# Expert results added into one zeroed row per token, with the gates carried beside the rows

### What does this kernel compute?

```python
xn = _layernorm(x, axis=-1)
s = _L0_attn_ref(xn, Wqkv, Wout)                   # causal attention with rope, then @ Wout.T
# _L0_ffn_ref:
probs = jax.nn.softmax(jnp.einsum('ti,ei->te', xt, gate_w), axis=-1)
expert_weights, expert_indices = jax.lax.top_k(probs, 2)
expert_weights = expert_weights / expert_weights.sum(axis=-1, keepdims=True)
x1 = jax.nn.silu(jnp.einsum('ti,eoi->teo', xt, w1))
x3 = jnp.einsum('ti,eoi->teo', xt, w3)
expert_outs_all = jnp.einsum('teo,eio->tei', x1 * x3, w2)
sel = jnp.take_along_axis(expert_outs_all, expert_indices[:, :, None], axis=1)
ffn = jnp.einsum('tai,ta->ti', sel, expert_weights)
out = x + s * _silu(ffn)
```

### Which lines change?

Each scattered row of `xg_d` grows from 514 to 516 columns of float16, so that the gate of the token for this expert travels behind its number. The copy to `ysb` scales by expert scale times gate, row by row. The second row of a token goes by the same number as the first, and the scatter adds into `y_d` (`compute_op=ALU.add`), which three DMAs fill with zeros during the attention; a scatter starts only when the one of the block before has landed. The half blocks use the halves of the two buffers as four slots with semaphores of their own. The ending reads one row per token and takes silu of it at once; all 16 pairs of tiles of `y_d` have a buffer of their own.

```diff
 # attention: the numbers and the gates
@@ sync
+                if g in ZERO_AT:
+                    sp.wait_ge(zero_set, 1)
+                    at = 1 + ZERO_AT.index(g) * ZEROS * P
+                    nothing = zeros[:, 0:2 * D].bitcast(F32).rearrange("p (o d) -> p o d", o=1).broadcast_to([P, ZEROS, D])
+                    sp.dma_start(y_d[at:at + ZEROS * P, :].rearrange("(n p) d -> p n d", p=P), nothing).then_inc(y_zeroed, 16)
@@ gpsimd
-                    pool.tensor_tensor(xhl_id, xhl_id, ids_step[:], ALU.add).then_inc(ids_moved, 1)
-                    pool.wait_ge(ids_moved, 1)
+                    pool.tensor_copy(xhl_gate, second_gate[:]).then_inc(gates_moved, 1)
+                    pool.wait_ge(gates_moved, 1)
@@ scalar: the exponential of the gates now behind 5 of the 9 sizes
             for m in range(SIZED):
+                if m == EXP_BEHIND:
+                    act.wait_ge(routed, EXP_AT)
+                    act.activation(per_token[:, 5], per_token[:, 4], ACT.Exp, scale=logit_scale[:]).then_inc(exped, 1)
                 size(m)
-            act.wait_ge(routed, EXP_AT)
-            act.activation(per_token[:, 5], per_token[:, 4], ACT.Exp, scale=logit_scale[:]).then_inc(exped, 1)
@@ vector, at the end of the routing
+                dve.wait_ge(exped, 1)
+                link(dve.tensor_scalar(per_token[:, 6], per_token[:, 5], 1.0, None, ALU.add))
+                link(dve.reciprocal(xhl_gate, per_token[:, 6]))
+                link(dve.tensor_tensor(second_gate[:], xhl_gate, per_token[:, 5], ALU.mult))
 # experts_and_ending
@@ sync, half blocks; half_slot(i) gives j = i % 4, b = j % 2, r = j // 2, landed = 16 * (i // 4 + 1)
-                    sp.wait_ge(up_done, 2 * t - 2 if i < 2 else LAST_HALF + i - 1)
-                    sp.wait_ge(ids_taken, t - 1)
+                    sp.wait_ge(up_done, LAST_HALF - 2 + 2 * b if i < HALF_SLOTS else LAST_HALF + i - HALF_SLOTS + 1)
+                    sp.wait_ge(ids_taken, FULL - 1 + b if i < HALF_SLOTS else t - HALF_SLOTS + 1)
-                    sp.dma_start_transpose(xgT[:, u, :, 0:P], xg_d[at:at + P, 0:2 * D]).then_inc(xT_in[u], 16)
+                    sp.dma_start_transpose(xgT[:, b, :, r * P:(r + 1) * P], xg_d[at:at + P, 0:2 * D]).then_inc(half_xT_in[j], 16)
@@ sync, ending
+            for n in range(PAIRS):
+                sp.dma_start(y[:, n], rows(y_d, 1 + 2 * P * n)).then_inc(y_in[n], 16)
+            for n in range(PAIRS):
+                sp.wait_ge(r2_done, n + 1)
+                sp.dma_start(rows(out, 2 * P * n), r2[:, n % OUT_RING]).then_inc(outs[n % OUT_RING], 16)
@@ gpsimd, full blocks
+                    after(pool, y_out[1 - u], (t - 1).halves(32, 32))
                     for r in range(2):
                         pool.indirect_dma_start(out=y_d, out_offset=bass.IndirectOffsetOnAxis(ap=row_of[:, u, r:r + 1], axis=0),
-                                                in_=ysb[:, u, r], in_offset=None).then_inc(y_out[u], 16)
+                                                in_=ysb[:, u, r], in_offset=None, compute_op=ALU.add).then_inc(y_out[u], 16)
@@ gpsimd, half blocks
+                        before, _, _, landed = half_slot(t - FULL - 1)
+                        pool.wait_ge(half_out[before], landed)
...
+                                            in_=ysb[:, b, r], in_offset=None, compute_op=ALU.add).then_inc(half_out[j], 16)
@@ scalar, full blocks
-                    act.activation(ysb[:, u], ps_y[u], ACT.Copy, scale=escale[:, 2:3]).then_inc(y_done, 1)
+                    act.wait_ge(ids_taken, t.times(1, 1))
+                    for r in range(2):
+                        act.activation(ysb[:, u, r], ps_y[u][:, r], ACT.Copy, scale=row_scale[:, u, r:r + 1]).then_inc(y_done, 1)
@@ scalar, ending: the two products by gates[:, 0] per pair are gone
-                act.activation(sg[:, n % 2], f2[:, n % 2], ACT.Silu).then_inc(g_done, 1)
+                act.activation(sg[:, n % 2], y[:, n], ACT.Silu).then_inc(g_done, 1)
@@ vector, full blocks; the same for half blocks
                             after(dve, y_out[b], t.halves(32))
+                            dve.tensor_scalar(row_scale[:, b], row_in[:, b].bitcast(F32)[:, :, 1], escale[:, 2:3], None, ALU.mult).then_inc(ids_seen, 1)
                             dve.scalar_tensor_tensor(out=dump[:], in0=rows, scalar=0.0, in1=spare[:, b], op0=ALU.is_equal, op1=ALU.mult).then_inc(ids_seen, 1)
@@ vector, ending: per pair r1 = s * sg and r2 = r1 + x are left
-                dve.scalar_tensor_tensor(out=f2[:, n % 2, j], in0=y[:, n % Y_RING, 1, j], scalar=gates[:, 1, 2 * n + j:2 * n + j + 1], in1=f1[:, n % 2, j],
-                                         op0=ALU.mult, op1=ALU.add).then_inc(f2_done, 1)
```

More of the change, by code:

```diff
@@ L28 @@
 HELD = 4
-XCOLS = 2 * D + 2
+XCOLS = 2 * D + 4
 AUG_PITCH = H * 4 * HD + 4 * HD
@@ L511 @@
 SCALES = 11
-GATES_AT = 2
+EXP_BEHIND = 5
+ZERO_AT, ZEROS = (11, 12, 13), 12
 SUMS_AT, SCALES_AT = (9, 2), (9, 12)
@@ L516, with attention @@
 STAGE_ROWS = (2, 2, 4)
-ROUTED = 14 + 2 + 26 + 6 + 6
+ROUTED = 14 + 2 + 26 + 6 + 6 + 3
 PADDED = ROUTED + 10
-def attention(nc, psum, qk_d, v_d, o_d, ident, ident_f, masks, pow2, w_all, xg_d, wts, escale, xhl, logits, rank_f, small, gates,
-              slot_of, expert_of, xhl_id, kT, qz, vt, load, probs_all, v_out, qk_out):
+def attention(nc, psum, qk_d, v_d, o_d, ident, ident_f, masks, pow2, w_all, xg_d, wts, escale, xhl, logits, rank_f, small,
+              slot_of, expert_of, xhl_gate, kT, qz, vt, load, probs_all, v_out, qk_out, y_d):
     with ExitStack() as ctx:
@@ L554, in attention @@
         assert 4 * WCOLS + SIZED * 1024 <= E * 2 * WCOLS - NT * XCOLS
-        ids_step = sb("ids_step", [P, NT], I32)
+        second_gate = sb("second_gate", [P, NT], F32)
         halved = sb("halved", [P, 2, 3], I32)
@@ L583, in attention @@
         o_copied, o_turned, den_done, o_done = (sem(n) for n in "o_copied o_turned den_done o_done".split())
-        ones_set, routed, ranked, exped, gated, scattered, ids_moved = (sem(n) for n in "ones_set routed ranked exped gated scattered ids_moved".split())
-        zero_set, zero_out = sem("zero_set"), sem("zero_out")
+        ones_set, routed, ranked, exped, scattered, gates_moved = (sem(n) for n in "ones_set routed ranked exped scattered gates_moved".split())
+        zero_set, zero_out, y_zeroed = sem("zero_set"), sem("zero_out"), sem("y_zeroed")
         w_squared, sq_added, w_joined = (sem(n) for n in "w_squared sq_added w_joined".split())
@@ L644, in _ @@
             store(GROUPS - 1)
+            sp.wait_ge(y_zeroed, 16 * len(ZERO_AT))
             for n in range(3):
@@ L656, in _ @@
             pool.memset(zeros[:], 0.0).then_inc(zero_set, 1)
-            pool.memset(ids_step[:], T).then_inc(zero_set, 1)
             pool.memset(total[:], 0.0).then_inc(w_added, 1)
@@ L665, in _ @@
                     pool.wait_ge(scattered, 16 * NT)
-                    pool.wait_ge(zero_set, 2)
-                    pool.tensor_tensor(xhl_id, xhl_id, ids_step[:], ALU.add).then_inc(ids_moved, 1)
-                    pool.wait_ge(ids_moved, 1)
+                    pool.tensor_copy(xhl_gate, second_gate[:]).then_inc(gates_moved, 1)
+                    pool.wait_ge(gates_moved, 1)
                 for t in range(NT):
-                    pool.indirect_dma_start(out=xg_d, out_offset=bass.IndirectOffsetOnAxis(ap=slot_of[:, k, t:t + 1], axis=0),
-                                            in_=xhl[:, t, :], in_offset=None).then_inc(scattered, 16)
+                    pool.indirect_dma_start(out=xg_d.bitcast(I32), out_offset=bass.IndirectOffsetOnAxis(ap=slot_of[:, k, t:t + 1], axis=0),
+                                            in_=xhl[:, t, :].bitcast(I32), in_offset=None).then_inc(scattered, 16)
             pool.wait_ge(routed, PADDED)
+            pool.wait_ge(zero_set, 1)
             for n in range(PADS):
@@ L851, in scale_weights @@
                     dve.tensor_scalar(w_scale[:], w_scale[:], 2.0 ** 14, None, ALU.mult).then_inc(ew_all, 1)
[L853 to L863, removed]
             taken = [0]
@@ L1002, in _ @@
                 for k in range(NU):
-                    if g == 0 and k % 2 == 0:
-                        make_gates((k - GATES_AT) // 2)
                     if (g, k) == SUMS_AT:
@@ L1171, with experts_and_ending @@
 PAIRS = NT // 2
-Y_RING, S_RING, OUT_RING = 8, 6, 4
+Y_RING, S_RING, OUT_RING = NT // 2, 6, 4
 AHEAD = 5
-def experts_and_ending(nc, psum, w_all, escale, expert_of, xg_d, y_d, spare_rows, x, o_d, woutt, out, ident, ident_f, gates):
+def experts_and_ending(nc, psum, w_all, escale, expert_of, xg_d, y_d, spare_rows, x, o_d, woutt, out, ident, ident_f):
     with ExitStack() as ctx:
@@ L1184, in experts_and_ending @@
         B2 = SLOT_BLOCK
-        row_in = sb("row_in", [P, 2, 2, 2], F16)
+        row_in = sb("row_in", [P, 2, 2, 2], I32)
+        row_scale = sb("row_scale", [P, 2, 2], F32)
         row_of = sb("row_of", [P, 2, 2], I32)
@@ L1200, in experts_and_ending @@
```

(141 more changed lines are left out.)

### Where does the old version spend its time?

How to read it: one execution, slowest core, us unless ns; L and a number is a source line. 1 busy time by engine, 2 the same in 40 slices (tenths; PEclk the granted TensorE clock), 3 DMA queues, 4 the chain that set the end, 5 groups by cost and what they waited for, 6 DMA issues and landing times. The chain is left out here.

```text
span 962.9 us, 26153 instructions
## 1 busy us (share of the span) xinstructions
PE 825.7 (86%) x9522; PEld 513.0 (53%) x9523; DVE 667.0 (69%) x1376; ACT 630.8 (66%) x1163; POOL 403.1 (42%) x335
## 2 busy tenths in 40 slices
PE   1687744699999979999999996997999999997784
PEld 0354421244444424444444442876888888884573
DVE  6898899899999969999999920333433433333258
ACT  2698832599999959999999996332444444433366
POOL 1000020575779969606999994021222222221200
PEclk9999965599999979999999998999999999998997
DMA  9268799245783695336653331665322222221196
GB/s 255 102 223 249 249 268 207 81 133 133 169 176 79 171 133 123 69 79 167 139 151 103 101 105 38 167 173 168 77 67 71 66 70 67 66 55 45 34 309 215
DMA packets 212610, 128.90 MB, mean 134 GB/s; under 512 B 162144, under 2 KB 192864, under 8 KB 212512
## 3 DMA queue, kind: packets, MB, share of 16 engines
q1 hardware_dynamic: 196864, 83.70, 36.2%
q0 software_dynamic: 12432, 39.11, 12.8%
q10 hardware_dynamic: 3216, 4.72, 1.9%
HBM read 52.88 MB, written 48.27 MB: 105 GB/s over the span
## 5 line engine op out<-in xcount | busy, mean ns | idle before, releaser
L770 ACT ACTIVATE probs<-psum,scales 128x512 f32<-128x512 f32 (+2 forms) x640 | 365.8, 665 | 42.3 <-PE psum L1059 19.3
L783 DVE TENSOR_REDUCE row_max<-psum 128x1 f32<-128x512 f32 (+3 forms) x640 | 366.3, 630 | 17.3 <-PE psum L1036 8.9
L1036 PE MATMUL psum<-kT,qz 64*128 64x512 f16 (+3 forms) x768 | 212.9, 348 | 33.3 <-DVE row_max L783 19.8
L1055 PE MATMUL psum<-qz,kT 64*128 64x512 f16 (+3 forms) x768 | 209.6, 332 | 12.4 <-DVE row_max L783 6.7
L1096 PE MATMUL psum<-probs,vt 128*32 128x256 f32 (+1 forms) x2560 | 192.8, 373 | 1.3 <-ACT probs L770 1.3
L1495 PE MATMUL psum<-xgT,w_all 128*128 128x256 f16 x1536 | 175.8, 275 | 13.7 <-DMA xgT<-xg_d 7.6
L1495 PEld LDWEIGHTS psum<-xgT,w_all 128*128 x1536 | 150.7, 99 | 33.9 <-issue 15.3
L1320 POOL DMA_INDIRECT y_d<-ysb,row_of x64 | 61.8, 965 | 215.8 <-issue 132.2
L1055 PEld LDWEIGHTS psum<-qz,kT 64*128 64x128 f16 x768 | 69.4, 94 | 147.0 <-ACT probs L770 87.9
L1418 DVE SCALAR_TENSOR_TENSOR hf<-psum,escale,sil 128x512 f32<-128x512 f32 x64 | 48.0, 751 | 88.9 <-ACT sil L1340 87.5
L1346 ACT ACTIVATE hh<-hf 128x512 f16<-128x512 f32 x64 | 40.3, 629 | 88.6 <-DVE hf L1418 88.6
(11 more groups left out here) (220 smaller groups left out, 1389.9 us busy)
## 6 DMA issues: line engine op xcount, KB each, us to landing
qk_d<-probs SPq DMA_DIRECT2D x32, 512.0 KB, 3.2
w_all<-y_d SPq DMA_DIRECT2D x32, 256.0 KB, 6.2
stage<-in_w1t POOLq DMA_DIRECT2D x13, 512.0 KB, 4.2
stage<-in_w3t POOLq DMA_DIRECT2D x13, 512.0 KB, 4.5
stage<-in_w2t POOLq DMA_DIRECT2D x13, 512.0 KB, 4.7
v_d<-probs SPq DMA_DIRECT2D x32, 136.0 KB, 2.9
vt<-v_d SPq DMA_DIRECT2D x16, 272.0 KB, 4.2
w_all<-in_x SPq DMA_DIRECT2D x4, 1024.0 KB, 8.2
```

Of the source, the lines that this page charges most:

```text
L770: act.activation(to, unit_view(SLOT["S", g, k], heads, hi - lo), ACT.Exp, scale=score_scale).then_inc(s_taken, 1)
L783: dve.tensor_reduce(row_max[:, 1 - c, place(heads[0]):place(heads[-1]) + 1, i], view, AX, ALU.max).then_inc(m_taken, 1)
L1036: m = pe.matmul(ps[:, n * w:end], qz[b][r, h // 2, i * P:(i + 1) * P], kT[b][r, h // 2, k0:k0 + w], start=True, stop=not masked)
L1055: m = pe.matmul(ps[:, at:at + w], kT[b][r, h // 2, j * P:(j + 1) * P], qz[b][r, h // 2, lo:hi], start=True, stop=not masked)
```

### How fast was the old version?

| what | us |
| --- | --- |
| median of 3 runs | 959.45 (958.28 to 964.17) |
| profiled execution's own time | 964.9 |
| its span in the trace | 962.9 |
| TensorE matmul, busy | 825.7 (86%) |
| VectorE, busy | 667.0 (69%) |
| ScalarE, busy | 630.8 (66%) |
| GpSimd, busy | 403.1 (42%) |

### Did it help?

New time over old: 1.0261, so slower.

The changed kernel takes 982.41 us (median of 4 runs, 980.88 to 994.77) against 958.88 us of the kernel before: 1.0261 of its time, interval 1.017 to 1.0352. It is slower, as the whole interval lies above 1; whether by more than 2% is open. The profiled execution after took 981.59 us, its span is 979.8 us. (The profiled execution of before, 964.9 us, lies 6 us above its median, so stages taken from the two traces sum to 16.9 us, not to 23.5.)

What follows compares the result with a forecast made beforehand. Full blocks were taken as bound by TensorE from 674 us on, the 7 earlier by the scatter loop, the ending keeping DMA 80% busy; 22 us gained and 24 lost gave 961 us, range 940 to 984.

Steps and rivals of the forecast that it cites:

- The gains: Half blocks about 11 us shorter through four slots, ending 11 us shorter through one row per token; together 22 us.
- The loss: Full blocks: 13 us over 24 blocks and 10 us over the 7 earlier; zeroing and routing links 1 us; together 24.
- The 36 us of the ending: Ending: 8.4 MB instead of 12.6 at 270 GB/s take 31 us; with start and tail 36 us.
- 8.4 a block: Full blocks: the scatter loop, 7.6 us with row scale and split copy, gains an estimated 0.8 us from the add.
- the quiet landing: Full blocks: a scatter's landing taken as 2.75 us, making the old loop 7.1 us, hidden under TensorE's 7.86.
- the gates: Full blocks: row scale (0.2 us) and split copy (0.3 us) lengthen the scatter loop from 7.1 to 7.6 us.
- The split of the loss: Full blocks: 0.55 us times 24 blocks is 13 us; the 7 earlier, loop-bound, lose 1.3 to 1.6 each, 10 us.
- The way that the prediction named for the other side: Full blocks: adding scatter lands 1.5 us later, blocks take 9.1 us, end near 983 us; slower by over 1%: 0.34.

Runs made afterwards that it cites:

- plain loads: Transposing loads replaced by plain loads of the same bytes, attention's score scale and row maxima set to 0: kernel before 951.15 us, changed kernel 972.64 us.

### Why the prediction came out as it did

The main cause of the slower time: the scatter that adds is longer than one that writes, and the full blocks run a loop through its landing: VectorE writes a block's row numbers only when an earlier scatter has landed, and the second half of the hidden values, the copy to `ysb` and the next scatter follow behind it. With the scatters writing again and all else of the change kept, the kernel lost 38.3 us (972.64 to 934.32, plain loads in both); with the adding scatters kept and only VectorE's row instructions moved behind the second half of the hidden values, it lost 35.4 us (972.64 to 937.26, plain loads again). The full blocks grew by 39 us, about 1.2 us for each of 32; half blocks and ending gave back 24.

- The forecast was 961 us, no clear change, as 22 us gained less 24 lost, with a range up to 984. Measured 982.4 us, inside the range but 1.6 us from its end. The gains came out in size: half blocks 12.9 us (11 were said), ending 11.1 (11 were said, 36 us against 35.6 measured). The loss was mis-sized: 39 us in the full blocks.
- Part of the gains was luck. In the half blocks TensorE's idle time, which the four slots were to remove, fell by 8.2 us (11.1 to 2.9); the other 4.7 are TensorE's busy time, 38.7 to 33.9 us for about the same matmuls, at a granted clock of 1.00 (the 2.4 GHz level) where the mean was 0.90. The 36 us of the ending were worked out from bytes at 270 GB/s; measured were 236 GB/s, and the chain that ended last holds TensorE until 11.6 us before the end.
- The term that was wrong is the estimate that an adding scatter puts 0.8 us into the loop, "8.4 a block". The loop measured 9.17 us. The DMA alone is what was allowed for: in the medians the time from issue to landing, less GpSimd's instruction, goes from 2.4 - 0.96 = 1.44 to 3.8 - 1.55 = 2.25 us, 0.8 more. What was missed is GpSimd: its instruction grows from 0.96 to 1.55 us, and the loop holds two of them in a row, so the add costs 0.8 + 2 x 0.59 = 2.0 us. Of these, 1.4 us lie between the second scatter's issue and its landing (2.4 to 3.8), 0.6 in the first scatter's instruction.
- The Trainium skill, page "DMA: Bandwidth & Descriptors", section "SWDGE vs HWDGE vs iDMA", has GpSimd compute the descriptors of its DMAs, and section "Rules for kernel authors" says that an accumulate reads its destination and writes it later. The traces agree in direction: instruction and DMA grew together, and the packets of the software queue with them (12,432 to 19,248). That the added packets are these reads is not shown.
- A smaller slip went the other way: for the quiet landing the prediction took 2.75 us from a half block; the median is 2.4, so the old loop was nearer 4.4 + 2.4 = 6.8 us than 7.1. With 2.0 for the add and 0.3 for the gates, which were put at 0.5 (without row scale and split copy the loop is 8.82 instead of 9.17), it comes to 9.1, close to the 9.17 measured.
- The split of the loss was off as well: 13 us were put on the 24 later blocks and 10 on the 7 early ones. From the first to the eighth block's scatter the kernel after needs 68.9 us where before needed 64.9: 4 us for the early blocks; the later ones carry 35. The early blocks did wait for the landing, as was said, but there the landing of an adding scatter came hardly later: up to 668 us its median from issue to landing is 5.1 us against 5.2 before, and with plain loads 4.9 against 4.3 when the same kernel's scatters write. That is no more than GpSimd's longer instruction. Why the DMA's share of the add vanishes beside the early loads, the runs do not show.
- The way that the prediction named for the other side, a landing 1.5 us later, blocks of 9.1 us and an end near 983 us, is close to what happened, in part by errors that cancel: the landing came 1.4 us later, the first scatter's instruction added 0.6 that it did not have, and it had put the landing before and the gates too high.
- That the new wait of a scatter for the one before costs nothing in the middle of the full blocks is shown: it stayed when the scatters only wrote (934.3 us, TensorE busy for 160.0 of 160 us there), and with adding scatters when the row instructions were moved (937.3 us, 150.0 of 150). In the first blocks it was not tested by itself.

What stays open: why the kernel before is slower in its first blocks with transposing loads beside them (64.9 against 58.5 us), what sets the pace of the first blocks when the adding scatters' row instructions are moved, and the time of a kernel with moved row instructions and transposing loads, which was not tried.

### What carries over to other kernels?

Before a cost is put off the critical path, add up the loop that it belongs to, through every buffer that it must give back, and compare it with the pace of the stage: here 6.8 us stood under 7.86, and 2.3 us more turned a hidden loop into the limit of 32 blocks. An operation that changes its kind (a write that becomes an add) is to be priced at each engine that it passes, the issuing one too. Where an in-order engine must wait for a transfer, the place of that wait in its work can matter more than the transfer's length: moving three small instructions gave 35 us back, measured with plain loads.

### What was not expected of the hardware?

An indirect DMA of 128 rows of 1 KB that adds took GpSimd 1.55 us to issue instead of 0.96, and its landing came 0.8 us later beyond that in the quiet part of the stage, but not beside the loads of the first blocks (median 5.2 us from issue to landing when it writes, 5.1 when it adds). The packets of the software queue rose by 6,816 for 71 scatters, 96 for each, at the same 39.1 MB; with the add taken out they were 12,432 again. Why 96 and not another number, the runs do not show.
